# Attention logits gathered ahead of the projected rows, and a first sigmoid behind two blocks

### What is the reference?

```python
# third layer: four heads of 64 channels
h = jnp.maximum(_layernorm(x), 0.0)
xt = jnp.matmul(h, weight).reshape(-1, heads, out_ch)
alpha_l = jnp.einsum('ehd,hd->eh', xt[row], attn_l)
alpha_r = jnp.einsum('ehd,hd->eh', xt[col], attn_r)
alpha = jax.nn.softmax(jax.nn.leaky_relu(alpha_l + alpha_r, 0.01), axis=1)
tmp = jnp.einsum('nh,nhd->nd', alpha[:n], xt[col[:n]])
x = x + jnp.broadcast_to(tmp[:, None, :], (n, heads, out_ch)).reshape(n, heads * out_ch)
# fourth layer
h = jnp.maximum(_layernorm(x), 0.0)
x0_i = leaky(h @ W1 + b1); x0_j = leaky(h @ W2 + b2)
a1 = x0_i @ wa1 + ba1[0];  a2 = x0_j @ wa2 + ba2[0]
att = jax.nn.sigmoid(a1[row] + a2[col])
out = jax.ops.segment_sum(att[:, None] * x0_j[col], row, num_segments=n)
x = x + out + h
```

### What was edited?

The eight logit columns of all 25 tiles are now made first, by matmuls of their own into one bank (25 x 8 columns), drained in one copy, and `tab_l` is stored at once; the 256-column projections follow, two tiles to a bank, with no logit columns. The transposes of `gT2` are no longer interleaved with them. GpSimd gathers all 25 tiles of `tab_l`, then all 25 of `tab_x`. VectorE makes the logits of step q + 1 in the middle of step q, and ScalarE takes the exponentials of step q + 1 ahead of the square roots of step q. Ahead of pass 4 ScalarE drains the two `a1` blocks that the first unit reads, makes the first sigmoid, and then drains the other five.

```diff
--- before.py
+++ after.py
@@ -184,11 +184,9 @@
     for li in range(3):
         add(f"agg1{li}", dense[1 + li], "V")
         add(f"cv{li}", pairs, "V")
-    for g in range(-(-NT // 4)):
-        add("gT2", [(j, g) for j in range(JH)], "A")
-        if g:
-            add("xt", [(t,) for t in range(4 * g - 4, 4 * g)], "A")
-    add("xt", [(t,) for t in range(NT - 1 - (NT - 1) % 4, NT)], "A")
+    add("gT2", tg, "A")
+    add("logits", [(0,)], "A")
+    add("xt", pairs, "A")
     add("gT3", tg, "A")
     add("xj", pairs, "V")
     add("xi", [(j, b) for j in range(JH) for b in range(NB)], "A")
@@ -752,10 +750,10 @@
             for pi in range(4):
                 stream(pi)
 
+            sp.wait_ge(drained_a, nth[number["logits", (0,)]])
+            sp.dma_start(tab_l.rearrange("(t p) c -> p t c", p=P), xt_nat[:, :, XE:XW]).then_inc(l_stored, 16)
             for s in range(NSPLIT):
-                sp.wait_ge(drained_a, nth[number["xt", ((s + 1) * LG - 1,)]])
-                if s == NSPLIT - 1:
-                    sp.dma_start(tab_l.rearrange("(t p) c -> p t c", p=P), xt_nat[:, :, XE:XW]).then_inc(l_stored, 16)
+                sp.wait_ge(drained_a, nth[number["xt", (((s + 1) * LG - 1) // 2,)]])
                 sp.dma_start(tab_x[s * LG * P:(s + 1) * LG * P].rearrange("(t p) c -> p t c", p=P),
                              xt_nat[:, s * LG:(s + 1) * LG, 0:XE]).then_inc(xt_stored, 16)
             sp.wait_ge(filled, number["h3", (JH - 1, NB - 1)] + 1)
@@ -832,15 +830,13 @@
                 pool.dma_start(ix[0:LAST, NT - 1:NT], dram[full:N].unsqueeze(1)).then_inc(gi_ready, 16)
             pool.wait_ge(gi_ready, 64)
             pool.wait_ge(l_stored, 16)
-            for s in range(NSPLIT):
-                for t in range(s * LG, (s + 1) * LG):
-                    pool.indirect_dma_start(el[:, t, :], None, tab_l,
-                                            bass.IndirectOffsetOnAxis(ap=i_src[:, t:t + 1], axis=0)).then_inc(edge_l[s], 16)
-                if s == 0:
-                    pool.wait_ge(xt_stored, 16 * NSPLIT)
-                for t in range(s * LG, (s + 1) * LG):
-                    pool.indirect_dma_start(xt_edge[:, t, :], None, tab_x,
-                                            bass.IndirectOffsetOnAxis(ap=i_dst[:, t:t + 1], axis=0)).then_inc(edge_x[s], 16)
+            for t in range(NT):
+                pool.indirect_dma_start(el[:, t, :], None, tab_l,
+                                        bass.IndirectOffsetOnAxis(ap=i_src[:, t:t + 1], axis=0)).then_inc(edge_l[t // LG], 16)
+            pool.wait_ge(xt_stored, 16 * NSPLIT)
+            for t in range(NT):
+                pool.indirect_dma_start(xt_edge[:, t, :], None, tab_x,
+                                        bass.IndirectOffsetOnAxis(ap=i_dst[:, t:t + 1], axis=0)).then_inc(edge_x[t // LG], 16)
 
             pool.wait_ge(ln_out, 4 * NT)
             pool.tensor_tensor(x_nat, x_nat, g_nat, ALU.add).then_inc(x_plus, 1)
@@ -871,8 +867,6 @@
                         for j in range(JH):
                             bank = empty_bank(act, number[stage, (j, g)])
                             emptied(act.activation(dest[:, j, ts[0] * P:(ts[-1] + 1) * P], bank[:, 0:len(ts) * P], ACT.Copy))
-                        if stage == "gT2" and g:
-                            copy_rows(g - 1)
                     copied[0] = upto
 
                 if stage == "hT":
@@ -888,12 +882,9 @@
                 if stage:
                     copy_groups(-(-NT // 4))
                 if stage == "gT2":
-                    copy_rows(-(-NT // 4) - 1)
-
-            def copy_rows(g):
-                for t in tiles_of((g,), 4):
-                    bank = empty_bank(act, number["xt", (t,)])
-                    emptied(act.activation(xt_nat[:, t, :], bank[:, 0:XW], ACT.Copy))
+                    bank = empty_bank(act, number["logits", (0,)])
+                    emptied(act.activation(xt_nat[:, :, H:XW], bank[:, 0:NT * (XW - H)].rearrange("p (t c) -> p t c", t=NT), ACT.Copy))
+                    copy_pairs("xt", xt_nat[:, :, 0:H])
 
             def copy_pairs(stage, dest):
                 for g in range(-(-NT // 2)):
@@ -1052,7 +1043,13 @@
                 act.activation(al[:, ts, :], al[:, ts, :], ACT.Exp).then_inc(exp_out, 1)
 
 
-            layernorm(3, exponentials, "gT3", gT)
+            def exponentials_ahead(q):
+                if q == 0:
+                    exponentials(0)
+                if q + 1 < NSPLIT:
+                    exponentials(q + 1)
+
+            layernorm(3, exponentials_ahead, "gT3", gT)
             act.wait_ge(x_plus, 1)
             for s in range(NSPLIT):
                 high_step(4, s)
@@ -1061,11 +1058,12 @@
                     bank = empty_bank(act, number["xi", (j, b)])
                     emptied(act.activation(xiT[:, j, b * BLK:(b + 1) * BLK], bank[:, 0:BLK], ACT.Identity,
                                            bias=vec[:, V0["ab1"] + j:V0["ab1"] + j + 1]))
-            for b in range(NB):
-                bank = empty_bank(act, number["a1", (b,)])
-                emptied(act.activation(a1row[:, b * BLK:(b + 1) * BLK], bank[:, 0:BLK], ACT.Identity,
-                                       bias=epsc[:, 1:2]))
-            act.wait_ge(drained_a, nth[number["a1", (NB - 1,)]])
+            def drain_a1(blocks):
+                for b in blocks:
+                    bank = empty_bank(act, number["a1", (b,)])
+                    emptied(act.activation(a1row[:, b * BLK:(b + 1) * BLK], bank[:, 0:BLK], ACT.Identity,
+                                           bias=epsc[:, 1:2]))
+                act.wait_ge(drained_a, nth[number["a1", (blocks[-1],)]])
 
             def sigmoid(u):
                 _, gi, t, blocks = UNITS[FIRST[4] + u]
@@ -1077,8 +1075,11 @@
                 act.activation(att[u % ROWS][:, 0:w], a1row[:, c0:c0 + w], ACT.Sigmoid,
                                bias=a2[:, t:t + 1]).then_inc(att_sig, 1)
 
+            first_blocks = sorted({b for q in range(FIRST[4], FIRST[4] + AHEAD) for b in UNITS[q][3]})
+            drain_a1(first_blocks)
             for u in range(AHEAD):
                 sigmoid(u)
+            drain_a1(range(first_blocks[-1] + 1, NB))
             for q in range(FIRST[4], FIRST[5]):
                 if q + AHEAD < FIRST[5]:
                     sigmoid(q + AHEAD - FIRST[4])
@@ -1364,17 +1365,16 @@
 
             pe.wait_ge(gat_w_ready, 2 * JH)
 
-            def row_group(g):
-
-                pe.wait_ge(drained_a, nth[number["gT2", (JH - 1, g)]])
-                for t in tiles_of((g,), 4):
-                    bank = open_bank(number["xt", (t,)])
-                    for k in range(JH):
-                        m = pe.matmul(bank[:, 0:XW], gT2[:, k, t * P:(t + 1) * P], gatw[:, k, :],
-                                      start=(k == 0), stop=(k == JH - 1))
-                    m.then_inc(filled, 1)
-
-            to_T("gT2", g_nat, ln_out, 2 * NT, behind=row_group)
+            to_T("gT2", g_nat, ln_out, 2 * NT)
+            bank = open_bank(number["logits", (0,)])
+            for t in range(NT):
+                if t % 4 == 0:
+                    pe.wait_ge(drained_a, nth[number["gT2", (JH - 1, t // 4)]])
+                for k in range(JH):
+                    m = pe.matmul(bank[:, t * (XW - H):(t + 1) * (XW - H)], gT2[:, k, t * P:(t + 1) * P], gatw[:, k, H:XW],
+                                  start=(k == 0), stop=(k == JH - 1))
+            m.then_inc(filled, 1)
+            node_rows("xt", gT2, gatw[:, :, 0:H])
 
 
             to_T("gT3", g_nat, ln_out, 3 * NT)
@@ -1893,7 +1893,8 @@
 
             def mix_heads(q):
 
-                logits(q)
+                if q == 0:
+                    logits(0)
                 ts = slice(q * LG, (q + 1) * LG)
                 v.wait_ge(exp_out, q + 1)
                 do(v.tensor_reduce(am[:, 0, ts], al[:, ts, :], AX_X, ALU.add))
@@ -1903,6 +1904,8 @@
                     last = v.tensor_tensor(mix[:, ts, hd * OC:(hd + 1) * OC], xt_edge[:, ts, hd * OC:(hd + 1) * OC],
                                            al[:, ts, hd:hd + 1].to_broadcast([P, LG, OC]), ALU.mult)
                 do(last)
+                if q + 1 < NSPLIT:
+                    logits(q + 1)
                 do(v.tensor_tensor(mix[:, ts, 0:2 * OC], mix[:, ts, 0:2 * OC], mix[:, ts, 2 * OC:H], ALU.add))
                 do(v.tensor_tensor(mix[:, ts, 0:OC], mix[:, ts, 0:OC], mix[:, ts, OC:2 * OC], ALU.add))
                 for hd in range(HEADS):
```

### What does the profiler show before the change?

How to read it: one execution, slowest core, us unless ns; L and a number is a source line. 1 busy time by engine, 2 the same in 40 slices (tenths; PEclk the granted TensorE clock), 3 DMA queues, 4 the chain that set the end, 5 groups by cost and what they waited for, 6 DMA issues and landing times.

```text
span 3390.6 us, 41226 instructions
## 1 busy us (share of the span) xinstructions
PE 2492.2 (74%) x12402; PEld 2008.6 (59%) x12402; DVE 2286.9 (67%) x4379; ACT 1471.4 (43%) x3050; POOL 1105.6 (33%) x878
## 2 busy tenths in 40 slices
PE   4758751656565653667489999799999999908987
PEld 3512211555555552555378874598898898805876
DVE  4879962888888888999643343545645655446876
ACT  2358851545454541000055655444344344424765
POOL 0006777777777776666500000000000000051000
PEclk9878875555555555999799999899999999958999
DMA  9993223666666666666499990065465465241987
GB/s 374 380 376 44 23 34 51 188 189 189 189 190 190 190 190 135 175 176 170 113 345 355 382 345 0 17 189 166 125 189 168 125 190 168 89 84 40 355 299 261
DMA packets 332242, 632.26 MB, mean 186 GB/s; under 512 B 93155, under 2 KB 206556, under 8 KB 325372
## 3 DMA queue, kind: packets, MB, share of 16 engines
q1 hardware_dynamic: 240350, 550.88, 48.0%
q0 software_dynamic: 78464, 58.39, 11.3%
q10 hardware_dynamic: 13214, 20.35, 1.7%
HBM read 443.97 MB, written 185.52 MB: 186 GB/s over the span
## 4 chain that ended last, share of the span: by engine, by line
PE 30%; DMA 8%; DVE 7%; ACT 2%; POOL 1%; issue 1%; SPq 1%; DVEq 0%; ACTq 0%; POOLq 0%
PE banks L1197 23%; DMA ring<-pairs 8%; PE banks L1142 3%; PE banks L1169 2%; PE banks L1121 1%; DVE reg L1956 1%; PE banks L1373 1%; POOL pairs L799 1%; ACT reg L1022 0%; ACT reg L861 0%; POOL el L837 0%; DVE lhs_r L1755 0%; POOL reg L842 0%; DVE stats L1422 0%; DVE reg L1445 0%
## 5 line engine op out<-in xcount | busy, mean ns | idle before, releaser
L1197 PE MATMUL banks<-rows_r,lhs_r 128*128 128x448 f32 x3850 | 991.0, 377 | 56.7 <-DVE att_low L604 16.3
L1197 PEld LDWEIGHTS banks<-rows_r,lhs_r 128*128 128x128 f32 x3850 | 720.7, 191 | 136.6 <-DVE att_low L604 29.6
L799 POOL DMA_INDIRECT pairs<-wts x391 | 628.1, 1607 | 505.1 <-DMA weights<-ring 260.3
L606 DVE SCALAR_TENSOR_TENSOR ring_r<-ring,dinv,rows_r 128x896 fp32r<-128x896 f32 (+1 forms) x300 | 303.8, 1033 | 299.4 <-ACT rows_r L592 299.1
L592 ACT ACTIVATE rows_r<-ring,dinv 128x896 fp32r<-128x896 f32 (+1 forms) x300 | 284.8, 951 | 389.7 <-PE banks L1197 374.5
L837 POOL DMA_INDIRECT el<-tab_l,base_i x25 | 24.4, 977 | 1308.0 <-DMA tab_l<-reg 1300.7
L807 POOL DMA_INDIRECT reg<-tab_p,w x416 | 406.9, 978 | 126.8 <-issue 116.4
L1292 PE MATMUL banks<-lhs_r,oT 128*128 x416 | 205.3, 494 | 240.9 <-DVE reg L1653 233.5
L1197 PE MATMUL banks<-ring_r,lhs_r 128*128 128x448 f32 x1050 | 316.4, 371 | 0.0
L1333 PE MATMUL banks<-reg 128*128 128x256 f32 x832 | 214.0, 416 | 102.9 <-DVE reg L1747 96.1
L1292 PEld LDWEIGHTS banks<-lhs_r,oT 128*128 128x128 f32 x416 | 129.4, 311 | 267.3 <-issue 266.8
(11 more groups left out here) (258 smaller groups left out, 4238.4 us busy)
## 6 DMA issues: line engine op xcount, KB each, us to landing
ring<-weights SPq DMA_DIRECT2D x225, 448.0 KB, 3.3
ring<-pairs SPq DMA_DIRECT2D x200, 448.0 KB, 5.5
pairs<-ring SPq DMA_DIRECT2D x25, 3136.0 KB, 26.2
ring<-pairs SPq DMA_DIRECT2D x75, 896.0 KB, 6.7
zbuf<-reg SPq DMA_DIRECT2D x208, 256.0 KB, 3.1
reg<-zbuf SPq DMA_DIRECT2D x52, 1024.0 KB, 4.8
ring<-weights SPq DMA_DIRECT2D x75, 224.0 KB, 3.2
weights<-reg SPq DMA_DIRECT2D x42, 384.0 KB, 5.0
```

The source lines that it names most:

```text
L606: nc.vector.scalar_tensor_tensor(low, ring_slot(q)[0][:, 0:w], dinv[:, t:t + 1], high, ALU.mult, ALU.subtract).then_inc(rows_low, 1)
L799: pool.indirect_dma_start(pairs, bass.IndirectOffsetOnAxis(ap=ix_c[:, k:k + 1], axis=0), vals[:, k, :], None, compute_op=ALU.add).then_inc ...
L1197: m = pe.matmul(bank[:, 0:BLK], lhs[part], rows[:, c:c + BLK], start=first, stop=last)
```

### How fast was the old version?

| what | value |
|---|---|
| median of three runs | 3387.69 us (3386.99 to 3387.7) |
| the profiled execution's own time | 3392.35 us |
| its span | 3390.6 us |
| mean granted TensorE clock | 0.812 |
| busy PE, DVE, ACT, POOL | 74%, 67%, 43%, 33% |
| PE transpose, line 1104, 128 columns | 0.87 us on the chain for 8, 0.11 us each |
| PE matmul, line 1373, 264 columns | 3.56 us on the chain for 16, 0.22 us each |
| 2976 to 3062 us: PE, DVE, ACT, POOL busy of 86.00 us | 14.44, 42.95, 32.51, 52.69 us |

### What did the forecast say?

Between the last convolution and pass 4 a chain of waits, not TensorE or bandwidth, was taken to bind. Gathers and logits -1.5 us, early sigmoid -2.3 us: -3.8 us, hence 3383.9, said 3383.7 us, range 3379.0 to 3388.0.

### Faster or slower?

Run time stayed within half a per cent, up by 0.44%.

The changed kernel takes 3402.15 us, median of 14 runs, against 3387.7 us of 14 runs of the kernel before beside them: ratio 1.0044, 95% interval 1.0031 to 1.0057, so it is 10.5 to 19.3 us slower. The profiled execution took 3407.69 us, with a span of 3405.2 us and a mean granted clock of 0.807.

What follows compares the result with a forecast made beforehand.

Steps and rivals of the forecast that it cites:

- early first sigmoid: At pass 4: sigmoid's table load and first sigmoid move behind two of seven a1 blocks; stage starts 2.3 us sooner.
- the eight-column matmuls: Logit projection before the table store: 50 eight-column matmuls take 5.5 us (0.11 us each) to 10 us (0.2 us each).
- the start of the matmuls: Ahead of the logit matmuls: transposes of gT2 could end near 2945.6 us, with the narrow matmuls following then.
- The order of the gathers: First gather to last scales: 25 logit gathers first hold VectorE some 47.3 us; the stretch takes about 89.2 us.
- An exponential keeps VectorE idle for 5.3 us a step: Layer norm steps before pass 4: VectorE waits 3025.82 to 3031.17 us for the exponential; the change removes this 5.3 us wait.
- The way to the other side: Narrow matmuls at 0.2 us or worse, store still 9 us or more: wide gathers 6 us late, time about 3391 us.

Runs made afterwards that it cites:

- run 25: Not a run label: words of "made the run 25 us slower", said of the kernel before with the gather order alone changed; 3412.53 us, ratio 1.0074.

### Why was the prediction wrong?

The forecast was 3383.7 us (3379.0 to 3388.0), with 0.06 for slower by over 0.2%; the measured ratio is 1.0044 (1.0031 to 1.0057), a loss of 14.9 us at its centre. The main cause is that the logit matmuls, split off to make the logit table early, took 21.15 us on the chain of waits, against 5.5 to 10 us forecast, with TensorE's granted clock at 0.50 all the while. So the first gather of the table came 4.7 us later than before, not 13.8 us earlier, and nothing paid for the new gather order, which took 88.35 us in place of 77.43 us from the first gather to the last layer norm scales. Of the 15.7 us so lost, 4.1 us came back ahead of pass 4, where 2.3 us were forecast: 2.4 us by the early first sigmoid, and 1.7 us because the last products of the fourth layer (xi) met no dip of the clock this time.

**The term that failed: the eight-column matmuls.** The prediction gave the 50 of them 5.5 to 10 us, at 0.11 us (a transpose) to 0.2 us each. They took 21.15 us, 0.42 us each. Two things are in that factor.

The first is a mistake of reading. Both prices are those of one record. The trace has 50 records for the 50 transposes, but 100 for the 50 matmuls of 264 columns: a row of "x16, 3.56 us" on the chain is four tiles by two halves of the contraction, eight matmuls of 0.44 us and not sixteen of 0.22 us. So 50 narrow matmuls are 100 records, and at 0.11 us each they would be 11 us.

The second is TensorE's clock, which the prediction did not reckon with. The transposes that it took its price from ran at a granted clock of 1.00; the narrow matmuls ran at 0.50 from the first to the last. In the changed kernel's trace the records of 8 columns start 0.213 us apart at 0.50. At the same 0.50 the transposes (128 columns) start 0.21 us apart and the records of 256 columns behind them 0.427 us; at 1.00 it is 0.109 us and 0.216 us. So at one clock a record of 8 columns costs half of one of 256 and as much as one of 128, and the lower clock costs a factor of two. The kernel before shows the same of its narrow matmuls in another stage: the 784 records of 50 columns were busy for 189.7 us, 0.24 us each, at a granted clock of 0.50 (576 to 1268 us). At 1.00, and at the 0.109 us of a transpose, the 100 records would take 10.9 us; this is an estimate, and no run has them at that clock. It leaves about 10 us of the 21.15 us to the clock.

With half of the logit matmuls left out, the first gather came 9.3 us and the last scales 8.9 us earlier: their time lies on the chain. The Trainium skill, "TensorE: Matmul & The Clock Gate", section LDWEIGHTS (loading the stationary operand), gives a weight load as columns / 1.2 in ns, whatever the contraction, and "FP8 and Floating Point Precision", TensorE Precision Notes, says that true fp32 takes four passes. An estimate from the two is 4 x 107 = 427 ns per matmul. The trace agrees, with 423 ns, but shows it only at a granted clock of 0.50.

**A second slip on the same path: the start of the matmuls.** The transposes were to end 8.4 us behind their start. The first logit matmul began 12.3 us behind it, since the last transposes wait for ScalarE's last apply of the layer norm before, and then ran at a granted clock of 0.50: the last ten took 3.1 us, which at 0.109 us each would be 1.1 us. Start 3.9 us, matmuls 13.4 us over the middle of their term, drain and store about 1 us: that is nearly the whole distance between the first gather as forecast (24.3 us behind the first transpose) and as measured (42.9 us).

**The order of the gathers: mechanism and size right.** The prediction priced the stretch from first gather to last scales at 89.2 us, of which 47.3 us until VectorE has the rows of the second step. It measured 88.35 us (47.35 us of them until those rows), and 89.1 us with the old matmuls put back under the new order. Nearly all gathers are issued 1.26 to 1.3 us apart, those of 16 bytes a row and those of 1040 bytes alike, so 25 logit gathers ahead of any row cost the first step 31.65 us, where five had cost 6.4 us. The stretch was measured in all four combinations, with the matmuls of before in each, in us:

| | logits in their own step | logits of the next step within this one |
|---|---|---|
| gathers alternate | 77.4 | 81.5 |
| all logit gathers first | 100.5 | 89.1 |

The gather order alone made the run 25 us slower (ratio 1.0074, 1.0051 to 1.0098). The nested logits win 11.4 us of that stretch back, but lose 4.0 us where gathers alternate, because the step then waits for the next step's rows. The kernel before is the best corner of the four. The prediction knew this loss, some 12 us, and set against it a first gather 13.8 us earlier, which never came.

**"An exponential keeps VectorE idle for 5.3 us a step": misread.** That idle time, from 3025.82 to 3031.17 us, holds a wait for gathered rows of 3.70 us and one of 0.61 us for the exponential, as the timeline of the kernel before shows:

```profile
3029.74 0.18 DVE L1889 TENSOR_TENSOR al<-el,reg 128x20 f32<-128x20 f32 x1 [3.70 <-DMA reg<-tab_x,tot]
...
3031.17 0.17 DVE L1899 TENSOR_REDUCE am<-al 128x5 f32<-128x20 f32 x1 [0.61 <-ACT al L1052]
```

The chain of waits followed ScalarE, since two releasers came within a fraction of a us of each other; ten gathers take about 12.9 us and the chain's period was 13.3 us, so removing one limit left the other. With the nested logits alone the kernel was 4 us slower by its ratio of 1.0012, not faster by 5 to 10 us (interval 0.9995 to 1.0029). This slip did not touch the sum, because the step of 9.05 us came out nearly right (8.8 to 8.9 us) once all gathers run ahead.

**The early first sigmoid: right.** 2.3 us were forecast; TensorE's idle time ahead of pass 4 went from 6.36 to 3.97 us, 2.4 us less, and is 3.97 us in each of the three kernels that have this part and 6.36 us in each of the three that lack it. It was not run alone.

**The way to the other side was named, but too small.** "The narrow matmuls run at 0.2 us or worse" was said to end at 3391 us. They ran at 0.42 us, which by the same sum is some 11 us more, near 3402 us. That this meets the measured 3402.15 us is in part luck: the late start of the matmuls (3.9 us) is not in that sum, and neither are the 1.7 us of the xi products.

What stays open: no run holds TensorE's clock at 1.00 under the narrow matmuls, so its share of their time is an estimate. If it had stayed there, from the last ten transposes on, the first gather would have come some 12 us earlier by the same estimate, and the changed kernel would have been within a few us of the kernel before. For three of the four experiments the interval of the whole time includes no change, and the split above rests on one trace each. From the first transpose on, the pair of traces differs by 11.6 us up to pass 4 and by 9.2 us up to the end, while the many runs give 10.5 to 19.3 us; the rest is not placed. Behind pass 4's start the stretch to the end varies between 255.9 and 262.3 us over the six traces, with no order by kernel, so the 2.4 us by which it is shorter after than before is not put down to the change.

### What carries over to other kernels?

Before splitting a narrow product off a wide one, count the records against the matmuls of the source, price a narrow matmul by the nearest narrow row and not by its columns, and look at the granted clock of that row: in fp32, 50 matmuls of 8 columns took 21.15 us, all at a granted clock of 0.50, where the wide ones that carried the same columns before had run at 1.00. Where one engine issues a fixed number of gathers at a fixed pace, their order decides when the first consumer can start; here it was best to put what a step needs together, step by step (77.4 us against 100.5 us for the stretch). When two waits end within a us of each other in each period, a change that takes away one is worth no more than the difference, so look at every wait inside the gap before giving its length to one engine.

### What was not expected of the hardware?

- A fp32 matmul is two records in these traces, and narrowness stops paying early. A record of 8 columns takes 0.213 us at a granted clock of 0.50, as much as a transpose of 128 columns at that clock; one of 256 columns takes 0.427 us at 0.50 and 0.216 us at 1.00.
- Matmuls of 8 columns did not bring the clock back. TensorE's records filled 21 us without a gap, and the granted clock stayed at 0.50 (1.2 GHz); it was 1.00 again 3.9 us after the matmuls of 256 columns had begun. With half of the logit matmuls it was 0.50 under them too, and 1.00 some 4.6 us after the wide ones had begun.
- The store of the logit table, 3200 rows of 16 bytes, landed after 8.07 to 12.29 us in six traces. With no other store right behind it, it took 8.07 and 9.42 us; in the four kernels that issue the last row store 0.4 us behind it, 8.92 to 12.29 us. One trace of each can't tell traffic from scatter: the kernel before and the one with its matmuls put back issue the same stores, and took 8.92 and 11.12 us.
- A short idle time and a dip in the clock behind it. In the kernel before, TensorE idled 2.34 us ahead of the second part of the xi products, and the granted clock was 0.76 in the mean of the next 7.1 us (0.50 in the middle of them); after, it idled 1.52 us and kept 1.00. The same 36 records took 15.49 and 13.80 us. The last columns of the stretches are the granted clock, DMA share and GB/s; before,

```profile
3095.90:3103.00 7.10, 7.07 (x15) 3.39 (x16) 7.00 (x16) 4.63 (x8) 0.00 (x0) 0.76 0.00 0
```

and after:

```profile
3117.00:3124.00 7.00, 7.00 (x19) 3.65 (x20) 6.90 (x16) 4.57 (x8) 0.00 (x0) 1.00 0.01 2
```

This is 1.7 of the 4.1 us won back ahead of pass 4. The six traces are of one mind: with 2.34 us of idle time (before) and 2.53 us (nested logits alone) the 36 records took 15.49 us; with 1.52 us (after), 1.60 us (old matmuls back), 2.05 us (half of the logit matmuls) and 2.14 us (gather order alone) they took 13.80 us. Whether the idle time alone decides it was not tried.
